# The last layer's attention core: three PSUM banks for maxima, maxima rows and group transposes

### Which function is being tuned?

```python
# last layer: B 4, 512 queries, 512 keys, 32 heads of 16
logits = jnp.einsum('bqhd,bkhd->bhqk', q, k) * scale
w = jax.nn.softmax(logits, axis=-1)
attn = jnp.einsum('bhqk,bkhd->bqhd', w, v)
```

### What was edited?

In the last layer `psM` gets three banks instead of two and the separate bank `px` goes away. Maxima blocks, the transposes of the maxima rows and the transposes of a finished group take the three banks in turn. Each waits for the reader of what stood in its bank three uses before. The scores of the loop's second unit move from ahead of the first two maxima blocks to behind them. The first layer's core, which shares the code, is left as it was.

```diff
+    NRING = 3 if rope else 2
-        psS, psM, po, px = ps("S", [P, 4, S]), ps("M", [P, 2, S]), ps("o", [P, S]), ps("x", [P, S])
+        psS, psM, po = ps("S", [P, 4, S]), ps("M", [P, NRING, S]), ps("o", [P, S])
+        px = None if rope else ps("x", [P, S])
...
             if n in at_rows:
                 use.append(("rows", at_rows[n]))
+            if rope and n % UPG == 4 and n >= UPG:
+                use.append(("turned", n // UPG - 1))
         if rope:
-            use = [x for x in use if x[0] == "max"]
+            use.append(("turned", TG - 1))
         for i, x in enumerate(use):
-            ring[x] = (i % 2, use[i - 2] if i >= 2 else None)
+            ring[x] = (i % NRING, use[i - NRING] if i >= NRING else None)
...
             def reader_of(x):
                 if x is not None and x[0] == "max":
                     pe.wait_ge(max_done, x[1] + 1)
+                elif x is not None and x[0] == "rows":
+                    pe.wait_ge(rows_ev, x[1] + 1)
                 elif x is not None:
-                    pe.wait_ge(rows_ev, x[1] + 1)
+                    pe.wait_ge(a_done, x[1] + 1)
...
             def maxima_rows(g):
                 pe.wait_ge(m_ready, g + 1)
-                if rope:
-                    if g >= 3:
-                        pe.wait_ge(a_done, g - 2)
-                    if g:
-                        pe.wait_ge(rows_ev, g)
-                    bank = px[:]
-                else:
-                    slot, previous = ring["rows", g]
-                    reader_of(previous)
-                    bank = psM[:, slot, :]
+                slot, previous = ring["rows", g]
+                reader_of(previous)
...
             def turned(g, i):
                 if rope:
+                    reader_of(ring["turned", g][1])
                     pe.wait_ge(o_ev, g + 1)
-                    if g:
-                        pe.wait_ge(a_done, g)
-                    pe.wait_ge(rows_ev, min(TG, g + 3))
...
                 scores_t(n + 2)
-                scores_t(n + 3)
+                if not rope:
+                    scores_t(n + 3)
                 if g and s == 3 and not rope:
                     turned(g - 1, 1)
                 more(n)
+                if rope:
+                    scores_t(n + 3)
                 values(n + 1)
                 more(n + 1)
```

More of the change, by code:

```diff
@@ L1671, in attention_core_block @@
         wo = sb("wo", [P, D])
-        psS, psM, po, px = ps("S", [P, 4, S]), ps("M", [P, 2, S]), ps("o", [P, S]), ps("x", [P, S])
-        psT = px[:].rearrange("p (j q) -> p j q", q=P)
-        t4 = px[:].rearrange("p (j h c) -> p j h c", h=GH, c=VC)
+        psS, psM, po = ps("S", [P, 4, S]), ps("M", [P, NRING, S]), ps("o", [P, S])
+        px = None if rope else ps("x", [P, S])
         sem = env.sem
@@ L1714, in attention_core_block, with turned_bank, heads_of @@
                 use.append(("rows", at_rows[n]))
+            if rope and n % UPG == 4 and n >= UPG:
+                use.append(("turned", n // UPG - 1))
         if rope:
-            use = [x for x in use if x[0] == "max"]
+            use.append(("turned", TG - 1))
         for i, x in enumerate(use):
-            ring[x] = (i % 2, use[i - 2] if i >= 2 else None)
+            ring[x] = (i % NRING, use[i - NRING] if i >= NRING else None)
+        def turned_bank(g):
+            return psM[:, ring["turned", g][0], :] if rope else px[:]
+        def heads_of(g):
+            return turned_bank(g).rearrange("p (j h c) -> p j h c", h=GH, c=VC)
         def chunk(g, i):
@@ L1861, in maxima_rows @@
                 pe.wait_ge(m_ready, g + 1)
-                if rope:
-                    if g >= 3:
-                        pe.wait_ge(a_done, g - 2)
-                    if g:
-                        pe.wait_ge(rows_ev, g)
-                    bank = px[:]
-                else:
-                    slot, previous = ring["rows", g]
-                    reader_of(previous)
-                    bank = psM[:, slot, :]
-                out = bank.bitcast(F16)
+                slot, previous = ring["rows", g]
+                reader_of(previous)
+                out = psM[:, slot, :].bitcast(F16)
                 for j in range(TPB):
@@ L1944, in turned @@
                     pe.wait_ge(a_done, g + 1)
+                bank = turned_bank(g)
                 for j in range(TPB):
-                    last = nc.tensor.transpose(psT[:, j, :], oT[:, i, j * P:(j + 1) * P], env.id32[:])
+                    last = nc.tensor.transpose(bank[:, j * P:(j + 1) * P], oT[:, i, j * P:(j + 1) * P], env.id32[:])
                 last.then_inc(ot_T, 1)
@@ L1997, in group_rows @@
                     act.wait_ge(row_in[g % 2], 32 * (g // 2))
-                bank = px[:] if rope else psM[:, ring["rows", g][0], :]
+                bank = psM[:, ring["rows", g][0], :]
                 nc.scalar.activation(mrow[:, g % 2, :], bank.bitcast(F16)[0:NR, 0:S], ACT.Copy).then_inc(rows_ev, 1)
@@ L2059, in inverse @@
                     dve.wait_ge(b_done, g)
-                v.reciprocal(rec[:], t4[:, :, :, 0:NOUT]).then_inc(inv_done, 1)
+                v.reciprocal(rec[:], heads_of(g)[:, :, :, 0:NOUT]).then_inc(inv_done, 1)
             def normed(g, i):
-                b = g // NG
+                b, t4 = g // NG, heads_of(g)
                 if g % NG == 0 and b and i == 0:
@@ L2067, in normed @@
                     dve.wait_ge(ot_T, g + 1)
+                    if g:
+                        dve.wait_ge(a_done, g)
                     ch.link(v.reciprocal(rec[:, :, :, 0], t4[:, :, :, HD]))
```

### Where does the old version spend its time?

One profiled execution on the slowest core, in us unless ns is written; L12 is line 12 of the kernel. 1 busy time (PEld: TensorE's weight loads), 2 busy tenths in 40 slices (PEclk: granted clock), 3 DMA queues, 4 the chain that ended last, 5 costly groups with the idle time before them and its releaser, 6 DMA issues. The chain is left out here.

```text
span 3273.7 us, 40929 instructions
## 1 busy us (share of the span) xinstructions
PE 2484.6 (76%) x14030; PEld 1189.8 (36%) x14030; DVE 2208.8 (67%) x3515; ACT 1608.9 (49%) x2270; POOL 1123.7 (34%) x800
## 2 busy tenths in 40 slices
PE   2987897899879826666662899819788887847992
PEld 1442332444434302222222677615322222424661
DVE  6665764445456889999986666565688885555664
ACT  2543554254333745555541555535466675212873
POOL 5765665011001236666660222055510000001444
PEclk9987999899989958898995999959799999868996
DMA  3641220220000000000001777546502201102997
GB/s 129 203 159 47 81 81 35 85 84 1 4 1 12 1 1 1 0 0 0 0 0 64 254 240 238 168 128 225 174 8 78 65 14 65 53 26 79 326 310 234
DMA packets 159972, 300.71 MB, mean 92 GB/s; under 512 B 33347, under 2 KB 79183, under 8 KB 157382
## 3 DMA queue, kind: packets, MB, share of 16 engines
q1 hardware_dynamic: 136918, 219.23, 19.3%
q0 software_dynamic: 22896, 79.44, 8.4%
HBM read 206.08 MB, written 92.27 MB: 91 GB/s over the span
## 5 line engine op out<-in xcount | busy, mean ns | idle before, releaser
L2039 DVE TENSOR_REDUCE ac_nmax<-ac_M 128x1 f32<-128x512 f32 (+1 forms) x768 | 497.2, 688 | 151.9 <-PE ac_M L1853 147.4
L2017 ACT ACTIVATE ac_PT<-ac_S 128x1024 f32<-128x1024 f32 x384 | 371.3, 1018 | 159.1 <-PE ac_S L1888 139.2
L3185 POOL TENSOR_TENSOR sc_hc<-sc_h,sc_cs 128x1024 f32<-128x1024 f32 x128 | 300.9, 2358 | 158.7 <-DVE sc_h L3300 96.8
L3300 DVE TENSOR_TENSOR_SCAN sc_h<-sc_dA,sc_dB 128x1024 f32<-128x1024 f32 x128 | 292.1, 2283 | 12.3 <-ACT sc_dA L3266 12.3
L3220 PE MATMUL sc_y<-sc_hc,ident 128*128 128x512 f32 x512 | 257.6, 630 | 18.1 <-DVE x_res L3316 15.8
L3266 ACT ACTIVATE sc_dA<-ss_delta,sc_A 128x511 f32<-128x511 f32 x256 | 166.0, 682 | 29.9 <-DVE sc_h L3300 29.2
L1853 PE MATMUL ac_M<-KT,QT 64*128 64x512 f16 (+1 forms) x384 | 141.4, 430 | 39.9 <-DVE ac_nmax L2039 23.0
L3198 PE MATMUL sc_b<-ss_bc,sc_sel 128*128 128x512 f16 x128 | 53.8, 420 | 154.8 <-DVE sc_dB L3292 123.3
L3292 DVE TENSOR_TENSOR sc_dB<-ss_du,sc_b 128x1024 f32<-128x1024 f32 x128 | 156.1, 1220 | 18.9 <-PE sc_b L3198 7.6
L3271 ACT ACTIVATE sc_cs<-sc_c 128x512 f32<-128x512 f32 x128 | 76.3, 596 | 184.7 <-POOL sc_hc L3185 181.7
L817 POOL DMA_INDIRECT mo_g<-normalised,mo_cur x108 | 138.0, 1278 | 59.1 <-POOL mo_cur L813 42.6
(11 more groups left out here) (517 smaller groups left out, 6036.6 us busy)
## 6 DMA issues: line engine op xcount, KB each, us to landing
slot_results<-mo_o SPq DMA_DIRECT2D x54, 512.0 KB, 4.0
keys_t<-ap_kto SPq DMA_DIRECT2D x32, 512.0 KB, 2.6
queries_t<-ap_qto SPq DMA_DIRECT2D x32, 512.0 KB, 2.7
mo_up<-in_w_gate SPq DMA_DIRECT2D x23, 704.0 KB, 5.3
mo_up<-in_w_up SPq DMA_DIRECT2D x23, 704.0 KB, 6.8
mo_up<-in_exp_up SPq DMA_DIRECT2D x31, 512.0 KB
mo_dn<-in_exp_down SPq DMA_DIRECT2D x31, 512.0 KB
mo_dn<-in_w_down SPq DMA_DIRECT2D x23, 512.0 KB
```

The source lines that it names most:

```text
L2017: nc.scalar.activation(PT[:, n % PTB, :, :], psS[:, 2 * (n % 2):2 * (n % 2) + 2, :], ACT.Exp, scale=SCALE / (SQK * SQK)).then_inc(exp_done, 1)
L2039: last = v.tensor_reduce(out[:, :, 0], sc[:, 0:MAIN], AX.X, ALU.max)
L3185: nc.gpsimd.tensor_tensor(hc[:, m % RC, :, :], h[:, m % RH, :, :], cs[:, m % 2, :].unsqueeze(1).to_broadcast([P, W, S]), ALU.mult).then_in ...
L3300: nc.vector.tensor_tensor_scan(h[:, m % RH, :, :].rearrange("p c s -> p (c s)"), dA[:, m % 2, :, :].rearrange("p c s -> p (c s)"), dB[:, m ...
```

### What were the times without the change?

| | |
|---|---|
| median of 3 runs | 3278.38 us (3276.82 to 3278.43) |
| the profiled execution | 3275.42 us, span 3273.7 us |
| VectorE busy over the span | 2208.8 us (67%) |
| TensorE busy over the span | 2484.6 us (76%) |
| row maxima (L2039), both attention cores that run this code | 497.2 us in 768 reductions |
| exponentials (L2017), both cores | 371.3 us in 384 |
| last maximum of the last layer | 2742.6 us from the start of the span |

### What was predicted before the run?

VectorE was taken to set the pace but starve, waiting for maxima matmuls. 18 us from the loop and 2 us ahead of it, off 3276.82 us, gave 3258 us, 8 in 10 between 3234 and 3275; faster 0.76.

### Faster or slower?

Change in run time: -0.48%.

The changed kernel takes 3262.0 us (median of 5 runs, 3257.25 to 3262.67) against 3276.82 us before (5 runs, 3272.66 to 3278.43). The ratio is 0.9952, 95% interval 0.9937 to 0.9966: faster by about half a per cent. The profiled execution of after has a span of 3260.0 us against 3273.7.

What follows compares the result with a forecast made beforehand.

Steps and rivals of the forecast that it cites:

- The chain: From a reduction's end over second maximum and values to the next reduction: 1.85 us before, 2.07 us with the moved pair.
- plain turn: Loop turn of four maxima without transposes or scaling: three reductions (1.87 us) cover the 2.07 us but for 0.20 us idle.
- The shared bank: Twice per group a transpose takes a bank: 0.82 us idle behind the maxima rows, 0.15 behind the group transposes.
- The loop's term: VectorE's idle time in the loop falls from 1.8 to 1.2 us per group; 0.6 us over about 30 groups, 18 us.
- turn behind the maxima rows: Loop turn where the rows' transposes take a bank: 2.07 us against two reductions (1.25 us) leaves 0.82 us idle.
- turn with the normalisation: Loop turn behind the group transposes: normalisation (0.25 + 0.42 us) fills the gap before; 0.15 us idle after.
- turn with the scaling of the maxima: Loop turn in which VectorE also scales the maxima (0.17 us): 0.04 us idle stays.
- The term ahead of the loop: The 34 maxima ahead of the loop may give 2 us more.
- The ways to slower: Third maximum waits for ScalarE's rows copy, values for the group copy: 0.9 us per group beyond the saving, 3288 us; slower 0.09.

### Why was the prediction right, and where two terms were off?

**What the change did.** The main cause of the gain is the third bank: with the ring of three alone, the scores in their old order, the kernel took 3236.3 us, 0.9869 of before, and a group of 16 maxima fell from 12.41 to 11.14 us. The other half of the change, the second unit's scores moved behind the first two maxima, is a loss: with two banks and this order alone it took 3306.7 us, 1.0083 of before, and 13.28 us a group. The whole, 3262.0 us and 12.00 us a group, is the sum of the two. This is why a change that removes a bound gives only half a per cent.

**The chain.** The forecast said that VectorE starves because the second maximum of a turn waits for a bank and the third stands behind values, and that a third bank gives one reduction of look-ahead while the moved pair takes 0.22 us of it. Measured: from the second maximum to values 0.53 us instead of 0.31. Idle time in a plain turn fell from 0.60 to 0.22 us (forecast 0.20), and grew from 0.60 to 0.82 with the order alone.

**The shared bank.** The forecast said that behind the maxima rows the ring is two deep again and 0.82 us stay idle, and 0.15 behind the group transposes. The trace of after shows 0.82 and 0.20. With the rows' transposes and their place in the ring left out, the 0.82 fell to 0.22, and a group took 11.41 us.

**The loop's term was too large.** It was forecast as 0.6 us a group over about 30 groups, 18 us. It measured 0.41 us a group and 10.9 us from the 34th maximum to the last normalisation, 8.9 of them behind the first normalisation. First, the gain was smaller in the turns where VectorE also does something else (a turn is four maxima, a group four turns; what a turn loses is its length beyond four reductions at 0.60 us and the other work between them):

| change in what a turn loses, us | forecast | measured |
|---|---|---|
| plain turn | -0.40 | -0.38 |
| turn behind the maxima rows | +0.22 | +0.22 |
| turn with the normalisation | +0.15 | +0.21 |
| turn with the scaling of the maxima | -0.56 | -0.46 |
| group | -0.59 | -0.41 |

The forecast let recorded lengths cover the chain: 0.17 us for the scaling, 0.67 for the two instructions of the normalisation, 0.62 for a reduction. By the starts the scaling delays the next reduction by only 0.07 us and the normalisation by 0.62, and reductions follow each other every 0.60. So they cover less. Second, only about 24 intervals between normalisations are regular; at 0.41 us they give 9.8. At the two places where a new batch element starts, two intervals together went from 28.41 to 28.12 us and from 26.90 to 27.54: the first pair fell a little and the second grew. The last three gained nothing, as the maxima are done by then.

**The term ahead of the loop was too small.** For the 34 maxima ahead of the loop 2 us were forecast, without a source; they measured 6.0 (26.8 us before, 20.9 after). At the granted clock of 0.50 a maxima matmul takes 0.60 us, so with two banks a reduction comes every 0.69 us and with three every 0.60: 2.7 us over the reductions away from the first scaling. The other 3.2 us lie around this scaling. The faster pace brings it ahead of a 3.5 us memset of GpSimd's. Before, the scaling and the reductions behind it stood still until that memset's end; after, only until the end of the copy ahead of it. That the six microseconds are the ring's doing is shown: the two kernels with two banks took 26.8 and 26.8 us from the first to the 34th maximum, the three with three banks 20.9, 20.9 and 20.7. The split between pace and memset is read from the rows; no run separates them.

**Luck in the total.** The loop came out 7 us short of its term and the stretch ahead of it 4 us over. The two errors partly cancel: against the forecast sum of 20 us stand 16.9 in this stretch of the trace, and 14.8 between the medians. That the total came within 4 us of the forecast is in part luck.

**The ways to slower.** It was feared that the third maximum waits for ScalarE's copy of the rows, and values for the group copy. In after's timeline the copy of the rows begins at 2598.84 and takes 0.59 us, and the maximum that needs its bank starts at 2601.29 behind values, which began at 2600.29. Values waits for the group copy only at the last two groups, as it does before. Neither wait came true in the loop.

### What carries over to other kernels?

Before deepening a ring, write down the chain that closes it, from the reader's end over the waiting matmul and all that stands behind it in the same engine's list to the reader's next start, and hold it against the depth times the reader's pace. Here what was moved into that stretch was paid in full each turn, 0.22 us for a pair of matmuls; try each half of such a change alone. A rare user that shares the ring makes it one shallower for a turn: here 0.6 us for each group. Take the pace of a reader, and what another instruction costs it, from starts and not from recorded lengths.

### What did the runs show of the hardware?

A VectorE instruction of 0.17 us on SBUF data can stand for microseconds behind GpSimd. The first scaling of the maxima took 4.29 us before and 4.28 us with two banks and the scores moved, ending with GpSimd's memset, and 0.95 and 0.94 us in the kernels with the whole change and with the ring alone. In the five kernels 18 scalings of this stage took longer than 0.2 us, and each ended within 0.05 us after the end of an instruction of GpSimd's. One also took 2.66 us at a batch start of after:

```profile
2453.93 3.43 POOL L1760 DMA_DIRECT2D QT<-queries_t  x3
...
2456.63 2.66 DVE L2057 TENSOR_SCALAR ac_mx<-ac_nmax 128x16 f16<-128x16 f32 x1
...
2457.35 1.90 POOL L1776 COPY ac_V<-Vc 128x2048 f32<-128x2048 f32 x1
```

It ended at 2459.29, and the copy at 2459.25, although the copy began after it; a DMA issue of GpSimd was under way when the scaling began. The reductions, which read PSUM, show no such times except where they overlap a scaling that stands; while GpSimd's memset of 2342.44 ran in after, they kept starting every 0.60 us. The Trainium skill, "SBUF — State Buffer", section "SBUF: two separate sides", describes the port pair that VectorE and GpSimd share as "an **exclusive lock**, not a bandwidth split", held for a whole instruction by whichever starts first. The row of 0.95 us agrees: the copy had begun 0.97 us before the scaling, and both ended within 0.05 us. The rows of 4.29 and 2.66 us agree in their ends but not in the order of starts: the memset and the copy with which they ended began 0.73 and 0.72 us after the scaling, and what ran at its start was a DMA issue of GpSimd's. That this scaling takes the pair, and that the DMA issue holds it, was not tested by itself.
